# Two graph layers with residual and normalisation: inputs laid out as the chip reads them, every slice split, one queue for the matrix

### Which function is being tuned?

```python
def _layernorm(x, axis=-1, eps=1e-05):
    m = jnp.mean(x, axis=axis, keepdims=True)
    v = jnp.var(x, axis=axis, keepdims=True)
    return (x - m) / jnp.sqrt(v + eps)

def reference(x, adj, L0_gnn_h, L1_gnn_W, L1_gnn_b):   # x, h: 8192 x 128; adj: 8192 x 8192; W: 128 x 128
    def _L0_gnn_ref(x, adj, h):
        return (1.0 - ALPHA) * (adj @ x) + ALPHA * h          # ALPHA = 0.1
    def _L1_gnn_ref(values, adjacency, W, b):
        fc_sc = values @ W + b
        d = jnp.sum(adjacency, axis=1)
        d_inv_sqrt = 1.0 / (jnp.sqrt(d) + OVERFLOW_MARGIN)
        laplacian = adjacency * d_inv_sqrt[:, None] * d_inv_sqrt[None, :]
        return laplacian @ fc_sc
    x = _layernorm(x + _L0_gnn_ref(x, adj, L0_gnn_h), axis=-1)
    x = _layernorm(x + _L1_gnn_ref(x, adj, L1_gnn_W, L1_gnn_b), axis=-1)
    return x
```

### What does the change do?

`kernel()` now lays out `x`, `h` and `adj` on the host so that each partition's part of a batch lies in one run of 8 KB, already turned; the output comes back tiled and is put in order on the host. The turning on VectorE, the whole slices and the identity matmuls are gone: all 2048 slice products are split. ScalarE makes the high part of a whole batch in one instruction, VectorE the low part, over the batch in its ring slot. SP's queue alone loads the matrix and `x`, one DMA of 1 MB a batch, into a ring of eight batches. There are three high buffers in place of two and a sixth bank of sums. The residual is taken from the split parts of `x` in SBUF, and VectorE adds the partial sums of LAST visits from SBUF. GpSimd computes nothing in the loop and issues the remaining DMAs.

```diff
 ROWS = 512
 TILES = ROWS // P
 CHUNK = 1024
+SLICES = CHUNK // P
 BATCH = 4
-RING = 3
-SLOTS = 4
-HIGHS = 2
+RING = 8
+HIGHS = 3
-SPACING = 8
+SPACING = 9
-BANKS = 5
+BANKS = 6
...
+        adj_in = nc.alloc_sbuf_tensor_at("adj_in", [P, RING, BATCH, ROWS], F32, offset=at + y_bytes)
+        low = nc.alloc_sbuf_tensor_at("low", [P, RING, BATCH, ROWS], F32R, offset=at + y_bytes)
...
+            def load_adj(n):
+                v, c, k, _ = batches[n]
+                sp.dma_start(adj_in[:, n % RING, :, :],
+                             adj[place(v), c][:, k * BATCH:(k + 1) * BATCH, :]).then_inc(adj_loaded[n % RING], 16)
...
+            load_x(0)
+            for n in range(4):
+                load_adj(n)
+            load_x(1)
+            for n in range(4, RING):
+                load_adj(n)
...
             for n in range(TOTAL):
                 if new_x(n) and new_x(n) + 1 < CHUNKS:
+                    load_x(new_x(n) + 1)
+                if n + RING < TOTAL:
+                    sp.wait_ge(multiplied, n + 1)
+                    load_adj(n + RING)
...
+            def lower(n):
+                t = n % RING
+                dve.wait_ge(high_ready, n + 1)
+                nc.vector.tensor_tensor(low[:, t, :, :], adj_in[:, t, :, :],
+                                        high[n % HIGHS][:, :, :].bitcast(F32), ALU.subtract).then_inc(low_ready, 1)
...
+            def sum_last(f):
+                v = ended[LAST][f]
+                dve.wait_ge(multiplied, end_batch[v])
+                dve.wait_ge(part_loaded[f % PARTS], 16 * (f // PARTS + 1))
...
+                nc.vector.tensor_tensor(last_acc[f % 2][:, :], acc[bank(v)][:, :], part_in[f % PARTS][:, :],
+                                        ALU.add).then_inc(last_summed, 1)
...
             def heighten(n):
-                t = n % SLOTS
-                s0, s1 = slices(n)
+                t = n % RING
+                act.wait_ge(adj_loaded[t], 16 * (n // RING + 1))
                 if n >= HIGHS:
                     act.wait_ge(highs_used, n - HIGHS + 1)
                     act.wait_ge(low_ready, n - HIGHS + 1)
...
+                nc.scalar.copy(high[n % HIGHS][:, :, :], adj_in[:, t, :, :]).then_inc(high_ready, 1)
...
                 pe.wait_ge(high_ready, n + 1)
+                for s in range(BATCH):
+                    for to, split, begins_here, _ in targets(n):
                         for u in (1, 0):
+                            last = nc.tensor.matmul(to, split[:, k * BATCH + s, u, :], high[n % HIGHS][:, s, :],
+                                                    start=begins_here and s == 0 and u == 1, stop=False)
                 last.then_inc(highs_used, 1)
...
+    laid = {
+        "x": inputs["x"].reshape(n // CHUNK, SLICES, P, f).transpose(0, 2, 1, 3),
+        "adj": inputs["adj"].reshape(n // ROWS, ROWS, n // CHUNK, SLICES, P).transpose(0, 2, 4, 3, 1),
+        "L0_gnn_h": inputs["L0_gnn_h"].reshape(n // ROWS, TILES, P, f).transpose(0, 2, 1, 3),
+    }
```

More of the change, by code:

```diff
@@ L36 @@
 EVACUATE = 2
[L37 to L46, removed]
-SPACING = 8
+ADD_X = 5
+LAST_COLUMN = 5
+ADD_H = 6
+STATS = 7
+NORMALISE = 8
+TURN_BACK = 10
+PART = 11
+BIAS = 12
+SPLIT_Y = 13
+STORE_PART = 12
+LOAD_H = 15
+SPACING = 9
 MID_SUM = 2
@@ L52 @@
 MID_NEXT = 6
-LAST_ROWS = 2
+LAST_SUM = 2
+LAST_ROWS = 3
 LAST_STATS = 5
@@ L87, in plan @@
     light = list(range(1, chunks))
-    steps += [(2, c, False) for c in light] + [(3, c, False) for c in light[:3]] + [(2, 0, True)]
-    steps += [(3, c, False) for c in light[3:]] + [(3, 0, True)]
+    steps += [(2, c, False) for c in light] + [(3, c, False) for c in light[:4]] + [(2, 0, True)]
+    steps += [(3, c, False) for c in light[4:]] + [(3, 0, True)]
     for i in range(2, chunks):
@@ L123, in bass_adj_resnorm @@
 def bass_adj_resnorm(nc, x, adj, h, w, b, out):
[L124 to L128, removed]
+    CHUNKS, _, _, F = x.shape
+    BLOCKS = h.shape[0]
+    assert F == P and adj.shape == (BLOCKS, CHUNKS, P, SLICES, ROWS)
     visits, steps = plan(CHUNKS)
@@ L187, in new_x @@
         return c if n % (2 * PER_CHUNK) == 1 and c < CHUNKS else None
[L191 to L215, removed]
     part_d = nc.dram_tensor("part_scratch", (BLOCKS, P, ROWS), F32).ap()
-    xt_v, ht_v, outt_v = tiled(x), tiled(h), tiled(out)
     with ExitStack() as ctx:
@@ L233, in bass_adj_resnorm @@
         YC = CHUNKS - 1
-        y_bytes = YC * SPLITS * 2 * F * 4
-        slot_bytes = BATCH * ROWS * 4
+        y_bytes = YC * SLICES * 2 * F * 4
+        x_bytes = CHUNKS * SLICES * 2 * F * 4
+        ring_bytes = RING * BATCH * ROWS * 4
         at = (nc.sbuf_base + 31) // 32 * 32
[L237 to L240, removed]
+        x_at = at + y_bytes + ring_bytes
+        sb("slab", [P, (y_bytes + ring_bytes + x_bytes) // 4])
+        y_split = nc.alloc_sbuf_tensor_at("y_split", [P, YC * SLICES, 2, F], F32R, offset=at)
         x_raw = nc.alloc_sbuf_tensor_at("x_raw", [P, CHUNKS, SLICES, F], F32, offset=at)
[L243 to L256, removed]
+        adj_in = nc.alloc_sbuf_tensor_at("adj_in", [P, RING, BATCH, ROWS], F32, offset=at + y_bytes)
+        low = nc.alloc_sbuf_tensor_at("low", [P, RING, BATCH, ROWS], F32R, offset=at + y_bytes)
+        x_split = nc.alloc_sbuf_tensor_at("x_split", [P, CHUNKS * SLICES, 2, F], F32R, offset=x_at)
         tiles_at = x_at + x_bytes // CHUNKS
@@ L259, in bass_adj_resnorm @@
                    for t in range(PARTS)]
-        acc_sb1 = nc.alloc_sbuf_tensor_at("acc_sb1", [P, TILES, P], F32, offset=tiles_at + PARTS * ROWS * 4)
+        acc_sb1 = nc.alloc_sbuf_tensor_at("acc_sb1", [P, ROWS], F32, offset=tiles_at + PARTS * ROWS * 4)
         normed1 = nc.alloc_sbuf_tensor_at("normed1", [P, TILES, F], F32, offset=tiles_at + (PARTS + 1) * ROWS * 4)
-        y_full = sb("y_full", [P, YC, F])
-        y_full2 = sb("y_full2", [P, YC - FULL2_Y, F])
+        high = [sb(f"high{t}", [P, BATCH, ROWS], F32R) for t in range(HIGHS)]
         x_sum = sb("x_sum", [P, 2, SLICES])
         x_shift = sb("x_shift", [P, 2, SLICES])
-        acc_sb = sb("acc_sb", [P, TILES, P])
-        resid = sb("resid", [P, TILES, F])
+        acc_sb = sb("acc_sb", [P, ROWS])
         h_in = sb("h_in", [P, TILES, F])
@@ L310, in y_of @@
         def y_of(c):
[L312 to L316, removed]
+            return y_split[:, c * SLICES:(c + 1) * SLICES, :, :] if c < YC else x_of(0)
         def x_of(c):
-            return (x_full[:, c, :], x_full2[:, c, :]), x_split[:, c * SPLITS:(c + 1) * SPLITS, :, :]
+            return x_split[:, c * SLICES:(c + 1) * SLICES, :, :]
         adj_loaded = [sem(f"adj_loaded{s}") for s in range(RING)]
-        first_loaded = [sem(f"first_loaded{k}") for k in range(PER_CHUNK)]
         x_loaded = [sem(f"x_loaded{c}") for c in range(CHUNKS)]
@@ L352, in bass_adj_resnorm @@
         last_col_ready = sem("last_col_ready")
+        x_high_added = sem("x_high_added")
         x_added = sem("x_added")
@@ L384, in bass_adj_resnorm @@
         out_stored = [sem(f"out_stored{t}") for t in range(2)]
[L385 to L406, removed]
         block = ctx.enter_context(nc.Block())
@@ L411, in _, with load_x @@
         def _(sp):
[L412 to L424, removed]
+            def load_adj(n):
+                v, c, k, _ = batches[n]
+                sp.dma_start(adj_in[:, n % RING, :, :],
+                             adj[place(v), c][:, k * BATCH:(k + 1) * BATCH, :]).then_inc(adj_loaded[n % RING], 16)
+            def load_x(c):
+                sp.dma_start(x_raw[:, c, :, :], x[c]).then_inc(x_loaded[c], 16)
+            load_x(0)
[4 more added lines that the diff above has]
+                load_adj(n)
             sp.dma_start(w_sb[:, :], w).then_inc(const_loaded, 16)
@@ L427, in _ @@
             for n in range(TOTAL):
[L428 to L434, removed]
                 if new_x(n) and new_x(n) + 1 < CHUNKS:
-                    load_x(sp, (0, 1), new_x(n) + 1)
-            for f in range(BY_SP, BLOCKS):
-                store_out(f)
+                    load_x(new_x(n) + 1)
+                if n + RING < TOTAL:
+                    sp.wait_ge(multiplied, n + 1)
+                    load_adj(n + RING)
             for t in range(2):
-                sp.wait_ge(out_stored[t], LOAD * (BY_SP // 2))
-                sp.wait_ge(out_stored_sp[t], LOAD * ((BLOCKS - BY_SP) // 2))
+                sp.wait_ge(out_stored[t], 16 * (BLOCKS // 2))
         @block.vector
@@ L449, in sum_x @@
                 nc.vector.memset(x_raw[:, c, :, F - 1], 1.0).then_inc(x_ones, 1)
-            def low_of_psum(n):
-                t = n % SLOTS
-                dve.wait_ge(high_ps_ready, psums[n + 1])
-                nc.vector.tensor_tensor(low[t][:, BATCH - 1, :], turned_ps[:, :],
-                                        high[n % HIGHS][:, BY_POOL[n % PER_CHUNK], :].bitcast(F32),
-                                        ALU.subtract).then_inc(low_ps_ready, 1)
-            def turn(n):
```

(206 more changed lines are left out.)

71 lines of the change are left out of this document (18 added, 53 removed).

### What did one profiled run look like?

The page is one execution under the profiler, slowest core; times in us unless marked ns, Lnnn a source line. Parts: engine busy times, 40 slices in busy tenths (PEclk is TensorE's granted clock), DMA queues, the critical chain, the costliest instruction groups (busy, mean ns, idle before and its releaser), DMA issues.

```text
span 1588.1 us, 18490 instructions
## 1 busy us (share of the span) xinstructions
PE 1535.6 (97%) x6166; PEld 1134.5 (71%) x6166; DVE 1278.5 (81%) x1612; ACT 825.9 (52%) x1308; POOL 1305.9 (82%) x632
## 2 busy tenths in 40 slices
PE   4899899999999999999999999999999999999997
PEld 2566677777777777777777777777777777766564
DVE  4788888788897878777688879787877887888886
ACT  4765555454554444444454446454544544556566
POOL 5999999887887777767678878787876887899997
PEclk9999999999999999999999999999999999999999
DMA  9999999999999999899899999999999999999995
GB/s 283 327 320 309 301 330 313 297 295 299 266 272 282 255 244 257 234 244 229 238 250 301 298 278 286 293 303 263 277 297 257 278 283 269 302 347 347 342 321 152
DMA packets 446270, 450.17 MB, mean 283 GB/s; under 512 B 17248, under 2 KB 440416, under 8 KB 446176
## 3 DMA queue, kind: packets, MB, share of 16 engines
q1 hardware_dynamic: 220352, 213.54, 49.7%
q10 hardware_dynamic: 216608, 211.84, 47.5%
q0 software_dynamic: 9216, 23.61, 4.9%
HBM read 438.44 MB, written 10.49 MB: 283 GB/s over the span
## 4 chain that ended last, share of the span: by engine, by line
PE 74%; DMA 10%; POOL 8%; DVE 3%; ACT 3%; issue 1%; ACTq 1%; DVEq 0%
PE acc L931 40%; PE acc L943 20%; PE acc L921 12%; POOL low L767 6%; DMA adj_in<-in_adj_dram 5%; DMA x_raw<-in_x_dram 4%; DVE turned L468 2%; POOL out_dram L820 1%; ACT x_raw L599 1%; PE nat L978 1%; ACT high L618 1%; ACTq L393 1%; DVE x_sum L447 1%; PE nat L952 0%; PE side L970 0%
## 5 line engine op out<-in xcount | busy, mean ns | idle before, releaser
L767 POOL TENSOR_TENSOR low<-turned,high 128x1024 fp32r<-128x1024 f32 (+1 forms) x400 | 1174.2, 2956 | 253.0 <-ACT high L618 250.0
L468 DVE STREAM_TRANSPOSE turned<-adj_in 128x1536 f32<-128x1536 f32 (+1 forms) x400 | 744.1, 1860 | 214.3 <-PE acc L943 179.5
L618 ACT CAST high<-turned 128x1024 fp32r<-128x1024 f32 (+1 forms) x400 | 506.5, 1266 | 697.9 <-PE acc L931 387.3
L931 PE MATMUL acc<-high,x_split 128*128 128x512 f32 x1900 | 613.4, 437 | 16.1 <-ACT high L618 16.1
L931 PEld LDWEIGHTS acc<-high,x_split 128*128 128x128 f32 x1900 | 360.0, 191 | 184.9 <-issue 79.1
L931 PE MATMUL acc<-high,y_split 128*128 128x512 f32 x1536 | 462.9, 410 | 0.5 <-ACT high L618 0.3
L931 PEld LDWEIGHTS acc<-high,y_split 128*128 128x128 f32 x1536 | 287.7, 188 | 93.3 <-issue 30.4
L943 PE MATMUL acc<-low,x_split 128*128 128x512 f32 x950 | 311.5, 393 | 7.6 <-POOL low L767 7.5
L943 PE MATMUL acc<-low,y_split 128*128 128x512 f32 x768 | 257.4, 391 | 2.5 <-POOL low L767 2.5
L475 DVE STREAM_TRANSPOSE turned_ps<-adj_in 128x512 f32<-128x512 f32 x326 | 233.7, 717 | 8.7
L454 DVE TENSOR_TENSOR low<-turned_ps,high 128x512 fp32r<-128x512 f32 x326 | 213.3, 654 | 20.3 <-ACT high L621 20.3
(11 more groups left out here) (75 smaller groups left out, 496.5 us busy)
## 6 DMA issues: line engine op xcount, KB each, us to landing
adj_in<-in_adj_dram SPq DMA_DIRECT2D x398, 512.0 KB, 8.8
adj_in<-in_adj_dram ACTq DMA_DIRECT2D x398, 512.0 KB, 10.3
part_scratch<-normed POOLq DMA_DIRECT2D x19, 256.0 KB, 6.0
resid<-in_x_dram POOLq DMA_DIRECT2D x64, 64.0 KB, 3.8
h_in<-in_L_gnn_h_dram POOLq DMA_DIRECT2D x64, 64.0 KB, 6.5
part_in<-part_scratch POOLq DMA_DIRECT2D x16, 256.0 KB, 6.8
out_dram<-normed POOLq DMA_DIRECT2D x40, 64.0 KB, 5.7
x_raw<-in_x_dram SPq DMA_DIRECT2D x16, 128.0 KB, 11.2
```

The costliest lines, as they stand in the source:

```text
L468: nc.vector.transpose(turned[t][:, 0:m, :].rearrange("p s (g r) -> p s g r", r=QUAD), view[:, k * BATCH:k * BATCH + m, :, :]).then_inc(tur ...
L618: nc.scalar.copy(high[n % HIGHS][:, 0:s1 - s0, :], turned[t][:, s0:s1, :]).then_inc(high_ready, 1)
L767: nc.gpsimd.tensor_tensor(low[t][:, s0:s1, :], turned[t][:, s0:s1, :], high[n % HIGHS][:, 0:s1 - s0, :].bitcast(F32), ALU.subtract).then_i ...
L931: last = nc.tensor.matmul(to, split[:, k * BATCH + s - 1, u, :], high[n % HIGHS][:, s - s0, :], start=False, stop=False)
```

### What were the times without the change?

| | before |
|---|---|
| time, median of 3 runs | 1590.93 us |
| profiled execution: its time, its span | 1589.9 us, 1588.1 us |
| TensorE busy | 1535.6 us, 97% |
| VectorE, ScalarE, GpSimd busy | 1278.5, 825.9, 1305.9 us |
| split slices, highs (L931) | 1900 + 1536 matmuls |
| split slices, lows (L943) | 950 + 768 matmuls |
| whole slices (L921), two records each | 372 + 256 + 32 records |
| partial sums by identity (L904), two records each | 32 records |
| DMA | 450.17 MB, mean 283 GB/s, 347 at most in a fortieth of the span |

### What was predicted before the run?

TensorE, busy 97% of the span, was taken as the bound: 1395 us of split slices + 28 us of small turns = 1423 us, plus about 65 us of start, waits and tail, gave 1488 us, range 1455 to 1535 us.

### What happened to the run time?

Change in run time: +2.2%.

The changed kernel takes 1625.12 us (median of 4 runs, 1622.63 to 1626.53) against 1589.88 us before: ratio 1.0221, 95% interval 1.0195 to 1.0246. It is about 2% slower: the whole interval lies above 1. 1488 us had been forecast.

A forecast was written before the change was run, and what follows sets the result against it.

The forecast's parts named there:

- The count of matmuls: On TensorE: 1502 us before, 1423 us after with all 2048 slices split at 0.68 us, so about 79 us less.
- some 65 us of start, waits and tail: Span outside TensorE's count: 86 us of start, early waits, lower first-stage clock and tail would shrink to about 65.
- The 28 us of small turns: On TensorE: some 28 us of small turns, counted the same before and after the change.
- Both fit: Per batch of 2048: VectorE about 2.2 us and ScalarE 1.9 us would keep up with TensorE's 2.72 us.
- The last stage: Short visits each add some 3 us of VectorE work; VectorE becomes level with TensorE and keeps about 10 us back.
- The named rival: SP's queue alone keeps 270 GB/s: 424 MB take 1567 us, about 1645 us with the software queue; slower given 0.05.

### Why was the prediction wrong?

The main cause of the slower time is the order of work on two engines, ScalarE and VectorE, each of which goes through its own program in order and stands still at a wait. In the changed kernel ScalarE makes the high of a batch, VectorE the low from it, and behind that low, in VectorE's own stream, stands the work that ends a block; ScalarE's block-ending work of the same batch waits for that, and ScalarE's next high stands behind it. With VectorE's block-ending work put ahead of the low, and nothing else changed, the kernel took 1499.41 us in place of 1625.12 us; with ScalarE's high made one batch earlier instead, 1491.01 us; with both, 1480.43 us. So the same operations, loads and matmuls take 9% less time in another order.

- **The count of matmuls held, and the total agrees partly by luck.** The forecast said that splitting all slices takes 79 us from TensorE (1502 to 1423 us, at 0.227 us a pass) and that some 65 us of start, waits and tail would stay on top. A pass did take 0.227 us after the change, where TensorE ran without a gap. With both orders mended the kernel took 1480.43 us, near the 1488 us forecast. But its span of 1477.7 us holds 1442.1 us of busy TensorE, 19 more than the count, and 35.6 us of idle time, 29 fewer than were allowed on top: the two errors partly cancel. The 28 us of small turns in the count rest on no row that was shown; they stand on both sides of the 79 us.
- **The step that failed is "Both fit".** This step held that the two engines keep up with TensorE. It compared throughputs, 2.2 us of VectorE and 1.9 us of ScalarE a batch against 2.72 us of TensorE. Both durations came out (2.29 and 1.92 us), but they only overlap if ScalarE can start the next high while VectorE lowers this one. At batches with block-ending work it could not: the trace shows 1.92 + 2.29 us and then the block-ending pieces of both engines in a row, 6.08 us from one high to the next. ScalarE waited 339 us in all for VectorE at six such places; before the change its waits for VectorE there were 20 us.
- **What hid it before.** VectorE's main work was then the turning, which feeds ScalarE and needs nothing of the same batch from it, and most lows were on GpSimd, which computed nothing at the ends of blocks. VectorE's stage at a batch needed only the highs of the batch before. The change turned the arrow round on the two engines that also end the blocks; that all lows went to VectorE mattered for its place in the order, not for its load of 66%. One wait for VectorE is new in another way: the residual is now added ahead of the root of the degree, and ScalarE waits 63.1 us for it, where it waited 3.4 us for TensorE before. That these things hid the lock is read from the code and the waits; no run tried it in the kernel before.
- **The last stage was mis-sized.** The forecast gave back about 10 us there, from VectorE's load. Visits are short there, so ends of blocks come close together: from 1400 us on ScalarE waits 31 times for VectorE over 46 batches, 99 us in all, and 60 of TensorE's 107 us of idle time behind 140 us lie in these last 222 us. Between 600 and 1400 us ScalarE waits 110 us at such places, but TensorE idles for 15 us only. A likely reason, not tried, is that some 79 of the 203 batches there have two targets and take TensorE 24 x 0.227 = 5.4 us each, nearly as long as the 6.08 us of a turn.
- **A second price was not in the sum.** TensorE's granted clock was 0.91, 0.90 and 0.86 in three stages behind 140 us with much idle time, and 1.00 from 240 to 1380 us in the kernel with both orders mended. Against that kernel, the same matmuls kept TensorE busy 42.4 us longer, beside 102.7 us of more idle time. The Trainium skill, page TensorE: Matmul & The Clock Gate, section Part 1: The HAM clock gate, says that TensorE's full rate is released by activity and taken back when it idles, between 1.2 and 2.4 GHz. The trace agrees: eight highs right behind 2.96 us of idle time took 3.25 us and not 1.82, at a granted clock of 0.60 and then 0.50. Not all idle time had this price: between 40 and 140 us TensorE idled for 12 us in several gaps, and the clock stayed at 1.00.
- **The named rival was the wrong one.** The forecast's way to a slower kernel was SP's queue alone at 270 GB/s and 1645 us. The time came out not far from it for another reason: with the matrix loads left out from the fifth batch on, the kernel still took 1620.99 us. With the orders mended, the one queue carried the kernel at 381 GB/s over 100 us without TensorE waiting.

Not tried: the same lows with fewer places at which ScalarE waits. What the 35.6 us left in the best order are worth was not split up either; 11.4 us of them are the wait for the first highs.

### What carries over to other kernels?

When a stage moves to another engine, redraw who waits for whom within one step of the pipeline, not only the busy times. Two engines that each work in program order and feed each other in both directions must do so across different steps: put the small results that the other engine waits for ahead of the long operation of the same step, or let the producer run one step ahead. In this profile the signs of the lock were that no engine was full, that two engines idled for each other by turns, and that the idle time was put down to many small operations.

### What was not expected of the hardware?

One queue with 8 KB runs moved more than the two queues with 1 KB runs did: in the kernel with both orders mended 421 and 420 GB/s in two fortieths of the span, against 347 at most before, with 59040 packets in SP's queue against 436960 in the two queues before. Whether the single queue, the longer runs or the greater demand made the difference was not tried. The Trainium skill, page DMA: Bandwidth & Descriptors, section Where 436 GB/s comes from, says that for transfers between HBM and SBUF the HBM's share of about 358 GB/s a core is what binds; its section Measured says that a core gets about that share when both cores of the memory's domain stream, and gives 425 GB/s for a core alone. The trace, with one core running, goes beyond that share, as the second says: 381 GB/s over 100 us.
